# One diagonal mask taken by VectorE, the other masks made smaller, and routing slots and shared rows handled elsewhere

## The chip, the cores and the metric

The kernel runs on one core of a Trainium2 chip. The metric is the device time of one execution in microseconds: 2230.12 us before the change, the median of 3 runs (2229.45 to 2231.81). It works with five engines that run side by side and wait for each other by semaphores: TensorE (PE, matmuls; PEld is its weight load), VectorE (DVE), ScalarE (ACT), GpSimd (POOL) and SyncE (SP, which issues transfers).

## The reference

Sixteen sequences of 256 tokens with 128 features pass through six blocks, each behind a layer norm and added to the stream x:

```
x = x + 0.5 * L0_ffn(norm(x))    # full attention, then a mixture of 8 experts, one per token
x = x + L0_attn(norm(x))         # causal attention with ALiBi
x = x + 0.5 * L0_ffn(norm(x))    # the same weights again
x = x + 0.5 * L1_ffn(norm(x))    # two of 8 experts per token, and a shared expert
x = x + L1_attn(norm(x))         # attention in a band: 32 keys back, 31 ahead
x = x + 0.5 * L1_ffn(norm(x))

# causal:   scores = where(key > query, -big, scores - slope * (key - query)); softmax over keys
# L1_ffn:   flat = hidden.reshape(-1, d); top_v, top_i = top_k(softmax(flat @ gate_W.T), 2)
#           out = 0.5 * shared(flat) / 8 + 0.5 * sum over the two of gate * expert(flat)
```

All attention blocks have 16 heads of 8 features.

## The kernel before

The program is a row of phases with a barrier between them: attention 0 (full), experts, attention 2 (16 causal items, then 16 full ones), experts, a routing phase with the shared expert, experts, attention 6 (band), experts with 32 shared blocks in front, and a last phase that adds the expert outputs and stores x. An item is one sequence.

**An attention phase** (`attention_phase`) is a software pipeline written out by hand: every engine runs through `bodies`, and in a body through eight steps u = 0 to 7, one for each pair of heads. In body i TensorE writes the first scores of item i-2 (`first`, queries on the partitions) and the second scores of items i-3 and i-4 (`second`, keys on the partitions), sums values, projects, transposes. The first scores serve only to find each row's maximum (`first_maximum` on VectorE). There is one pair of PSUM banks for them, `first_ps`: step u+1 of `first` waits on `first_max`, which VectorE raises when it has read step u. ScalarE takes the exponentials of the second scores. POOL cuts the queries and keys of item i into three bf16 parts (`cut`, lines 973 to 976), and SP sends them to HBM and back.

A causal item's masks come from TensorE, as a product of a mask with the identity that opens the PSUM group: two matmuls of 256 columns ahead of the first scores and two ahead of the second (`masks`, line 1273); a band item's are those of line 1275.

**Routing** follows five and six bodies behind (`Route`): VectorE normalises the rows, TensorE gives logits, VectorE chooses experts (`choices`) and turns counts into slots (`take_slots`): a product `placed` (L664), a sum `slot` (L672) and a cast to integers `s_idx` (L684). POOL then scatters the rows to their experts' regions in HBM (`scatter`, L702) and writes row names (`name_rows`, L714). In attention 2 and 0 the full items are routed, in attention 6 the band items. Where in a body these parts stand on VectorE is written out by hand (lines 1234 to 1260).

**An expert phase** (`moe_phase`) runs over blocks of 128 rows: SP loads a block, TensorE transposes it, multiplies up and down, ScalarE and VectorE take the middle, VectorE copies the result to `y` (L1652) and POOL scatters it to `outs`. In the last such phase 32 shared blocks come first, with rows that a name table sends to a third part of `outs`.

**The last phase** (`final_phase`) loads three parts of `outs` for each pair of tiles and adds them to x on VectorE: four products with gates (L1796) and one with a constant (L1801); SP stores x.

## Time and profile before

The profiled execution took 2230.55 us; its span from the first to the last instruction is 2228.8 us. The stages, from a table of busy times by stretch:

| stretch, us | stage | PE busy | DVE busy | POOL busy | a body or block |
|---|---|---|---|---|---|
| 15.9 to 355 | attention 0, full | 238.9 | 258.6 | 146.2 | 15.0 to 15.7 us, routed 17.1 |
| 530 to 690 | attention 2, causal items | 157.5 of 160 | 105.4 | 42.3 | 16.5 us |
| 760 to 960 | attention 2, full items | 163.6 of 200 | 178.2 | 97.1 | 15.6 us, routed 17.1 |
| 1640 to 1780 | attention 6, band, routed | 124.0 of 140 | 117.3 | 66.5 | 19.5 us |
| 1975 to 2190 | experts behind the shared blocks | 208.0 of 215 | 91.3 | 72.8 | |
| 2196 to 2228 | last phase | 0 of 32 | 25.6 | 0 | 1.7 us a pair of tiles |

Busy time tells how full an engine is; what bounds a stage shows in the timeline, in brackets behind an instruction: how long its engine stood idle before it, and which instruction ended that.

### The profile page before, as it was taken

The numbers are of one execution on the slowest core, as the hardware profiler recorded it, in microseconds if no ns is written. First come the engines' busy times: TensorE is split into PE (matmuls) and PEld (weight loads), VectorE is DVE, ScalarE is ACT, GpSimd is POOL, SyncE is SP. The second block draws the span as 40 slices with busy tenths as digits, with TensorE's granted clock in tenths as the row PEclk, the third lists the DMA queues.
The fourth block names the chain that finished last, engine by engine and source line by source line (L and its number), as shares of the span: only waits on it lengthen the run. The fifth ranks groups of instructions, "written<-read, shape, count | busy, mean of one in ns | idle before, by whom it ended". The sixth has DMA issues, their size and how long they took to land. (4 is left out here: it accounts for less than half of the span.)

```text
span 2228.8 us, 52504 instructions
## 1 busy us (share of the span) xinstructions
PE 1807.1 (81%) x18974; PEld 1349.5 (61%) x19000; DVE 1358.6 (61%) x3967; ACT 1066.9 (48%) x1898; POOL 845.8 (38%) x1156
## 2 busy tenths in 40 slices
PE   2788785949999988875879979994988994999991
PEld 1344445925555544443878869991445542999991
DVE  4799963226666789985228834444688874234445
ACT  1677662415655677764336634441444442234440
POOL 4445523432222444542336723332244434333330
PEclk9899987969999999998889989995999996999996
DMA  5455411234444344330224211113444421111115
GB/s 136 105 152 139 125 51 50 59 89 101 107 105 104 93 104 107 95 94 22 58 66 114 87 50 50 49 43 101 98 118 112 114 81 51 42 49 50 49 48 158
DMA packets 221221, 190.96 MB, mean 86 GB/s; under 512 B 26129, under 2 KB 195217, under 8 KB 220826
## 3 DMA queue, kind: packets, MB, share of 16 engines
q1 hardware_dynamic: 193112, 150.69, 26.9%
q0 software_dynamic: 14208, 29.52, 4.0%
q10 hardware_dynamic: 13650, 7.41, 1.1%
q8 instruction: 158, 2.59, 0.5%
q14 instruction: 93, 0.76, 0.1%
HBM read 102.94 MB, written 88.88 MB: 86 GB/s over the span
## 5 line engine op out<-in xcount | busy, mean ns | idle before, releaser
L1003 ACT ACTIVATE prob<-ps 128x1024 f32<-128x1024 f32 (+2 forms) x512 | 454.4, 887 | 316.4 <-PE ps L1308 313.6
L1139 DVE TENSOR_REDUCE m<-ps 128x4 f32<-128x1024 f32 (+1 forms) x384 | 417.0, 1086 | 127.1 <-PE ps L1290 119.0
L1705 POOL DMA_INDIRECT outs<-y,x_in x252 | 241.8, 960 | 473.3 <-DVE y L1652 472.7
L1737 PE MATMUL ps<-xT,ws 128*128 128x128 f32 x2896 | 363.6, 277 | 4.1 <-ACT xT L1673 2.0
L1737 PEld LDWEIGHTS ps<-xT,ws 128*128 128x128 f32 x2896 | 351.6, 194 | 3.5 <-issue 1.1
L1639 DVE TENSOR_TENSOR hidT<-sg,ps 128x512 f32<-128x512 f32 x174 | 119.7, 688 | 296.1 <-ACT sg L1661 296.1
L1753 PE MATMUL ps<-w,hidT 128*128 (+1 forms) x2016 | 267.0, 276 | 1.2 <-DVE hidT L1639 1.2
L1290 PE MATMUL ps<-k,q 48*128 48x256 bf16 (+2 forms) x2304 | 192.5, 257 | 77.7 <-DVE m L1139 69.8
L1326 PE MATMUL ps<-prob,v 128*32 128x256 f32 (+4 forms) x4608 | 251.4, 338 | 0.3
L1753 PEld LDWEIGHTS ps<-w,hidT 128*128 128x128 f32 x2016 | 245.6, 192 | 1.7 <-issue 1.6
L1661 ACT ACTIVATE sg<-ps 128x512 f32<-128x512 f32 x174 | 103.9, 597 | 273.8 <-PE ps L1737 273.8
L1290 PEld LDWEIGHTS ps<-k,q 48*128 48x128 bf16 (+1 forms) x2304 | 67.8, 96 | 223.3 <-DVE m L1139 114.6
L1308 PE MATMUL ps<-q,k 55*128 55x256 bf16 (+2 forms) x2304 | 186.3, 249 | 13.1 <-DMA q<-mT 5.8
L1137 DVE TENSOR_REDUCE m<-ps 128x2 f32<-128x256 f32 (+1 forms) x256 | 130.7, 553 | 103.9 <-PE ps L1290 103.9
L1326 PEld LDWEIGHTS ps<-prob,v 128*32 128x32 f32 x4608 | 125.5, 111 | 63.7 <-issue 23.1
L1275 PE MATMUL ps<-mask,idb 128*128 128x320 bf16 x512 | 118.4, 314 | 38.4 <-DVE m L1139 31.3
L1652 DVE COPY y<-ps 128x128 f32<-128x128 f32 x252 | 72.3, 287 | 118.8 <-PE ps L1757 116.5
L1308 PEld LDWEIGHTS ps<-q,k 55*128 55x128 bf16 x2304 | 83.3, 95 | 96.8 <-issue 63.4
L1745 PE MATMUL ps<-idf,x_in 128*128 128x128 f32 x252 | 71.0, 282 | 60.6 <-DMA x_in<-rows 60.6
L1273 PE MATMUL ps<-mask,idb 128*128 128x256 bf16 x512 | 102.6, 283 | 20.3 <-DVE m L1137 15.0
L1646 DVE COPY ws<-w 128x512 f32 x220 | 92.0, 420 | 38.6 <-issue 28.4
L1666 ACT ACTIVATE hidT<-ps 128x512 f32<-128x512 f32 x78 | 46.6, 598 | 98.3 <-PE ps L1737 94.6
(300 smaller groups left out, 3032.6 us busy)
## 6 DMA issues: line engine op xcount, KB each, us to landing
parts<-part SPq DMA_DIRECT2D x128, 192.0 KB
q<-parts SPq DMA_DIRECT2D x128, 192.0 KB, 3.4
k<-parts SPq DMA_DIRECT2D x128, 192.0 KB, 4.3
x_in<-rows SPq DMA_DIRECT2D x252, 66.0 KB, 1.9
parts<-part SPq DMA_DIRECT2D x128, 128.0 KB
parts<-part SPq DMA_DIRECT2D x128, 64.0 KB
w<-in_w SPq DMA_DIRECT2D x16, 384.0 KB
A<-outs ACTq DMA_DIRECT2D x48, 128.0 KB, 3.3
```

Source lines behind the costliest of these rows:

```text
L1003: nc.scalar.activation(prob[:, unit % 4, :, 0:width], second_ps[:, :, 0:width], ACT.Exp, scale=SCALE).then_inc(exp_done.sem, 1)
L1137: ins = nc.vector.reduce_max(m[:, qt, :, u], first_ps[:, :, at:at + kind.keys[qt][1]], AX)
L1139: ins = nc.vector.reduce_max(m[:, :, :, u], first_ps[:, :, 0:kind.first_width].rearrange("p h (t k) -> p t h k", t=2), AX)
L1275: nc.tensor.matmul(ps[:, h, 0:kind.width], c.idb[:, :], c.mask[:, at:at + kind.width], start=True, stop=False)
L1290: ins = nc.tensor.matmul(first_ps[:, h, at:at + count], c.q[half, r, u, qt * P:(qt + 1) * P], c.k[half, r, u, lo:lo + count], start=kind.f ...
L1308: ins = nc.tensor.matmul(second_ps[:, h, at:at + count], c.k[half, r, u, kt * P:(kt + 1) * P], c.q[half, r, u, lo:lo + count], start=kind. ...
L1326: ins = nc.tensor.matmul(pv_ps[32 * h:32 * h + 32, to:to + count], c.v[:, g % VDEEP, kt, 4 * j + h, :], prob[:, (2 * j + h // 2) % 4, h % ...
L1639: nc.vector.tensor_tensor(hidT[:, (i + 1) % 2, :], sg[:, (i + 1) % 2, :], up_ps[(i + 1) % 2][1], ALU.mult).then_inc(hid_done.sem, 1)
L1661: ins = nc.scalar.activation(sg[:, (i + 1) % 2, :], up_ps[(i + 1) % 2][0], ACT.Silu)
L1705: nc.gpsimd.indirect_dma_start(out=c.outs[:, :], out_offset=bass.IndirectOffsetOnAxis(ap=x_in[:, i % TURN, D:D + 1].bitcast(I32), axis=0), ...
L1737: ins = nc.tensor.matmul(up[w][:, f * P:(f + 1) * P], weights[:, f * P:(f + 1) * P], xT[:, (i + 1) % 4, :], start=bool(layer), stop=bool(l ...
L1753: ins = nc.tensor.matmul(y_ps[i % 2], hidT[:, i % 2, f * P:(f + 1) * P], c.w[:, bass.ds(e * stride + (ups * FF + f * D), D)], start=f == 0 ...
```

## The change

- Causal first scores (`first_maximum`, `first`): of the two diagonal blocks TensorE masks only the second one (two matmuls of 128 columns). For the first, VectorE adds the mask while it takes the maximum: `tensor_tensor_reduce` for each head of the pair, which becomes two instructions, the operation and a read of its accumulator.
- Causal second scores (`second`): the masks are four matmuls of 64 x 64 (`quarters`) instead of two of 128 x 128.
- Slots: the sum of the slots writes integers itself, the cast is gone; parts 1 to 3 of `take_slots` stand behind the maximum of step 1 in the next body; the scatter follows a body later in the code, and `name_rows` and `normalise` wait for an older scatter.
- Shared blocks: VectorE adds their result to x from PSUM; they aren't scattered, no names are written for them, and the last phase adds two parts, eight pairs deep.

```diff
@@ -277,13 +278,11 @@
...
-    if 6 <= i < 6 + SHARED_PIECES:
-        rows = TOKENS // SHARED_PIECES
-        at = (i - 6) * rows
-        sp.dma_start(c.rows[SHARED + at:SHARED + at + rows, :], t["shared_rows"][at:at + rows, :]).then_inc(c.prefilled, 16)
...
@@ -533,8 +532,9 @@
             return
         dve.wait_ge(self.rs_steps.sem, self.rs_steps.after(b))
+        if begun(b - self.deep):
+            dve.wait_ge(*self.sent(b - self.deep))
         if begun(b - 2):
-            dve.wait_ge(*self.sent(b - 2))
             if self.layer:
                 dve.wait_ge(self.shared_out.sem, self.shared_out.after(b - 2))
@@ -669,7 +669,8 @@
                 nc.vector.tensor_tensor(self.at_next[:, :, :], self.ex[:, r, :, :], chosen[1], ALU.mult)
                 nc.vector.reduce_sum(self.sum[:, :], self.ex[:, r, :, :], AX)
             for k in range(self.k):
-                ins = nc.vector.reduce_sum(self.slot[:, :, k], self.placed[:, k, :, :], AX)
+                with nc.allow_low_precision(reason="one whole number and zeros are added"):
+                    ins = nc.vector.reduce_sum(self.idx[:, r, :, k], self.placed[:, k, :, :], AX)
             ch.step(ins)
         if part == 3 and self.layer:
@@ -681,7 +682,6 @@
             ch.step(nc.vector.scalar_tensor_tensor(gates[:, :, 1], self.ex_next[:, :], 0.25, self.over_sum[:, :],
                                                    ALU.mult, ALU.mult))
         if part == self.slot_parts - 1:
-            ch.step(nc.vector.tensor_copy(self.idx[:, r, :, 0:self.k], self.slot[:, :, 0:self.k]))
             ch.end()
@@ -977,6 +976,8 @@
                 split.end()
             for i in bodies:
+                if routed(i - 7):
+                    routed(i - 7).scatter(nc, pool, (i - 7) % SEQS, (i - 7) % DEEP)
                 if routed(i - 5):
                     routed(i - 5).rsqrt(nc, pool, (i - 5) % SEQS)
                 if alive(i + 1) and i not in (0, 1):
@@ -986,8 +987,7 @@
                 if i in (0, 1):
                     run_of(i + 1).f.rsqrt(nc, pool, (i + 1) % SEQS)
                 if routed(i - 6):
-                    routed(i - 6).name_rows(nc, pool, (i - 6) % SEQS, (i - 6) % DEEP, 1)
-                    routed(i - 6).scatter(nc, pool, (i - 6) % SEQS, (i - 6) % DEEP)
+                    routed(i - 6).name_rows(nc, pool, (i - 6) % SEQS, (i - 6) % DEEP, DEEP)
             rt = routed(items - 1)
             for b in range(SEQS - rt.deep, SEQS):
@@ -1134,7 +1134,12 @@
                 if kind.causal:
                     for qt in range(2):
                         at = kind.first_at[qt]
-                        ins = nc.vector.reduce_max(m[:, qt, :, u], first_ps[:, :, at:at + kind.keys[qt][1]], AX)
+                        if kind.causal and qt == 0:
+                            for h in range(2):
+                                nc.vector.tensor_tensor_reduce(masked[:, h, :], first_ps[:, h, 0:P], c.after[:, :], 1.0,
+                                                               -BIG, ALU.add, ALU.max, m[:, 0, h, u:u + 1])
+                        else:
+                            ins = nc.vector.reduce_max(m[:, qt, :, u], first_ps[:, :, at:at + kind.keys[qt][1]], AX)
                 else:
                     ins = nc.vector.reduce_max(
@@ -1234,6 +1239,8 @@
                         first_maximum(i - 2, u)
                     if u == 0 and alive(i):
                         normalise(i)
+                    if u == 1:
+                        take_slots(i - 7, 1, 2, 3)
                     if u == 2:
                         choices(i - 6, 0)
                         if alive(i - 5):
@@ -1255,9 +1262,6 @@
                         take_slots(i - 6, 0)
                         if alive(i - 4):
                             divide_out(i - 4)
-                        take_slots(i - 6, 1)
-                    if u == 7:
-                        take_slots(i - 6, 2, 3, 4)
             dve.wait_ge(last.slots.sem, last.slots.after(SEQS - 1))
             blocks_of.fill(nc, dve)
@@ -1265,15 +1269,20 @@
         def _(pe):
             reader = {}
+            def quarters():
+
+                for low in range(2):
+                    for h in range(2):
+                        rows, to = slice(HALF * h, HALF * h + HALF), slice(HALF * low, HALF * low + HALF)
+                        out = second_ps[to, h, :].rearrange("p (b q) -> p b q", b=2)[:, :, 0:P]
+                        nc.tensor.matmul(out, c.idb[rows, rows], spread(c.halves[rows, low, :], 2, 1), start=True,
+                                         stop=False)
+
             def masks(kind, ps, at):
                 for h in range(2):
-                    if kind.causal:
-                        out = ps[:, h, :].rearrange("p (b q) -> p b q", b=2)[:, :, 0:P]
-                        nc.tensor.matmul(out, c.idb[:, :], spread(c.mask[:, at:at + P], 2, 1), start=True, stop=False)
-                    else:
-                        nc.tensor.matmul(ps[:, h, 0:kind.width], c.idb[:, :], c.mask[:, at:at + kind.width], start=True,
-                                         stop=False)
+                    nc.tensor.matmul(ps[:, h, 0:kind.width], c.idb[:, :], c.mask[:, at:at + kind.width], start=True,
+                                     stop=False)
             def first(g, u):
@@ -1282,7 +1291,10 @@
                     pe.wait_ge(operands_in.sem, operands_in.after(g))
                 if 8 * g + u > 0:
                     pe.wait_ge(first_max.sem, first_max.after(g, u))
-                if not kind.full:
+                if kind.causal:
+                    for h in range(2):
+                        nc.tensor.matmul(first_ps[:, h, 2 * P:3 * P], c.idb[:, :], c.after[:, :], start=True, stop=False)
+                if kind.band:
                     masks(kind, first_ps, MASK_AT[kind.name][0])
                 for qt, lo, count, at in kind.first_pieces:
@@ -1300,7 +1312,9 @@
                         pe.wait_ge(cleared[r].sem, cleared[r].after(0))
                 if 8 * g + u > 0:
                     pe.wait_ge(exp_done.sem, exp_done.after(g, u))
-                if not kind.full:
+                if kind.causal:
+                    quarters()
+                if kind.band:
                     masks(kind, second_ps, MASK_AT[kind.name][1])
                 for kt, lo, count, at in kind.second_pieces:
@@ -1644,12 +1658,17 @@
                     if i >= 0:
                         dve.wait_ge(up_done.sem, up_done.after(i))
                     nc.vector.tensor_copy(ws[:, b % 3, w, :], up_weights(expert, w, b)).then_inc(staged[w].sem, 1)
-                if alive(i):
+                if 0 <= i < shared:
                     dve.wait_ge(down_done.sem, down_done.after(i))
-                    if i >= 4:
-                        dve.wait_ge(*moved(y_out, i - 4))
-                    nc.vector.tensor_copy(y[:, i % 4, :], y_ps[i % 2]).then_inc(y_taken.sem, 1)
+                    nc.vector.scalar_tensor_tensor(c.X[:, i, :], y_ps[i % 2], 0.25 / E, c.X[:, i, :], ALU.mult,
+                                                   ALU.add).then_inc(y_taken.sem, 1)
+                elif alive(i):
+
+                    dve.wait_ge(down_done.sem, down_done.after(i))
+                    if i - shared >= 4:
+                        dve.wait_ge(*moved(y_out, i - shared - 4))
+                    nc.vector.tensor_copy(y[:, (i - shared) % 4, :], y_ps[i % 2]).then_inc(y_taken.sem, 1)
         @block.scalar
...
         def _(pool):
-            for i in range(blocks):
+            for i in range(shared, blocks):
                 pool.wait_ge(y_taken.sem, y_taken.after(i))
                 nc.gpsimd.indirect_dma_start(
                     out=c.outs[:, :],
                     out_offset=bass.IndirectOffsetOnAxis(ap=x_in[:, i % TURN, D:D + 1].bitcast(I32), axis=0),
-                    in_=y[:, i % 4, :], in_offset=None).then_inc(y_out[i % 4].sem, 16)
-            for b in range(blocks - 4, blocks):
+                    in_=y[:, (i - shared) % 4, :], in_offset=None).then_inc(y_out[(i - shared) % 4].sem, 16)
+            for b in range(blocks - shared - 4, blocks - shared):
                 pool.wait_ge(*moved(y_out, b))
@@ -1761,13 +1782,13 @@
 def final_phase(nc, c, t, n):
...
         ph = Phase(nc, ctx, n, c.stale)
-        y = c.A[:, 0:6 * deep, :].rearrange("p (r k t) d -> p r k t d", r=deep, k=3)
-        landed = [ph.count(f"landed{r}", 16 * 3) for r in range(deep)]
-        added = ph.chain("added", 3)
+        y = c.A[:, 0:4 * deep, :].rearrange("p (r k t) d -> p r k t d", r=deep, k=2)
+        landed = [ph.count(f"landed{r}", 16 * 2) for r in range(deep)]
+        added = ph.chain("added", 2)
...
                     act.wait_ge(added.sem, added.after(b - deep))
-                for k in range(3):
...
@@ -1796,9 +1817,8 @@
                         ins = nc.vector.scalar_tensor_tensor(x, y[:, r, k, tile, :], c.gates[:, 2 * b + tile, k:k + 1],
                                                              x, ALU.mult, ALU.add)
                     added.step(ins)
-                    dve.wait_ge(added.sem, added.so_far(b))
-                x = c.X[:, 2 * b:2 * b + 2, :]
-                added.step(nc.vector.scalar_tensor_tensor(x, y[:, r, 2, :, :], 0.25 / EXPERTS, x, ALU.mult, ALU.add))
+                    if k == 0:
+                        dve.wait_ge(added.sem, added.so_far(b))
                 added.end()
```

VectorE in a routed full body, from the maximum of step 5 on (`placed`, `s_idx`: slots; `m`: maxima; `mb`: their cast; `o`: divided outputs). Before:

```order
L1139 TENSOR_REDUCE m<-ps 128x4
L654 TENSOR_TENSOR place_2b<-ps,run 128x16
L658 TENSOR_TENSOR run<-ps,run 128x8
L1178 RECIPROCAL rden<-ps 128x32
L1180 TENSOR_TENSOR o<-ps,rden 128x256
L664 TENSOR_TENSOR placed_2b<-place_2b,best_2b 128x16
L1139 TENSOR_REDUCE m<-ps 128x4
L672 TENSOR_REDUCE slot_2b<-placed_2b 128x2
L684 CAST s_idx_2b<-slot_2b 128x2
L1125 CAST mb<-m 128x32
L1139 TENSOR_REDUCE m<-ps 128x4
L454 TENSOR_SCALAR A<-X,mv_2b,rs_2b 128x128 x2
```

and now:

```order
L1144 TENSOR_REDUCE m<-ps 128x4
L654 TENSOR_TENSOR place_2b<-ps,run 128x16
L658 TENSOR_TENSOR run<-ps,run 128x8
L1183 RECIPROCAL rden<-ps 128x32
L1185 TENSOR_TENSOR o<-ps,rden 128x256
L1144 TENSOR_REDUCE m<-ps 128x4
L1125 CAST mb<-m 128x32
L1144 TENSOR_REDUCE m<-ps 128x4
L453 TENSOR_SCALAR A<-X,mv_2b,rs_2b 128x128 x2
L1144 TENSOR_REDUCE m<-ps 128x4
L664 TENSOR_TENSOR placed_2b<-place_2b,best_2b 128x16
L673 TENSOR_REDUCE s_idx_2b<-placed_2b 128x2
```

Product and sum have moved behind the second maximum of the next body, and the cast is gone.

TensorE in the causal stage, from a step's first scores on (`mask,idb`, `after,idb` and `halves,idb`: masks). Before:

```order
L1273 MATMUL ps<-mask,idb 128x2x128 x2
L1290 MATMUL ps<-k,q 128x128 x6
L1273 MATMUL ps<-mask,idb 128x2x128 x2
L1308 MATMUL ps<-q,k 128x128 x6
L1378 MATMUL ps<-nT,wqkv 128x256 x2
L1388 MATMUL ps<-wqkv,nT 128x128 x2
```

and now:

```order
L1296 MATMUL ps<-after,idb 128x128 x2
L1302 MATMUL ps<-k,q 128x128 x6
L1278 MATMUL ps<-halves,idb 64x2x128 x4
L1322 MATMUL ps<-q,k 128x128 x6
L1392 MATMUL ps<-nT,wqkv 128x256 x2
L1402 MATMUL ps<-wqkv,nT 128x128 x2
```

The first masks are half as wide, the second ones are four quarters; nothing changes its place.

VectorE at the start of the causal stage (`masked,m<-ps,after`: mask and maximum; `m`: read of the accumulator). Before:

```order
L412 BN_STATS stats_2a<-X 128x6 x2
L417 BN_AGGR mv_2a<-stats_2a 128x2 x2
L1137 TENSOR_REDUCE m<-ps 128x2 x2
L454 TENSOR_SCALAR n_2a<-X,mv_2a,rs_2a 128x128 x2
L1137 TENSOR_REDUCE m<-ps 128x2 x8
```

and now:

```order
L411 BN_STATS stats_2a<-X 128x6 x2
L416 BN_AGGR mv_2a<-stats_2a 128x2 x2
L1139 ISA masked,m<-ps,after 128x128
L1139 ISA m 128x1
L1139 ISA masked,m<-ps,after 128x128
L1139 ISA m 128x1
L1142 TENSOR_REDUCE m<-ps 128x2
```

The first of the two reductions of a step has become four instructions.

## Rows read from the trace of the kernel before

**Rows 1.** Causal and full stage: window, its length, busy us (instructions) of each engine.
```profile
530.00:690.00 160.00, 157.53 (x2118) 91.86 (x2117) 105.41 (x261) 93.47 (x154) 42.30 (x48) 1.00 0.42 105
760.00:960.00 200.00, 163.64 (x1954) 97.13 (x1955) 178.19 (x384) 142.14 (x211) 97.09 (x173) 0.98 0.40 102
```

**Rows 2.** VectorE timeline, routed full body: start, us, line, out<-in [idle<-releaser].
```profile
860.63 1.23 DVE L1139 TENSOR_REDUCE m<-ps 128x4 f32<-128x1024 f32 x1
...
862.78 0.59 DVE L664 TENSOR_TENSOR placed_2b<-place_2b,best_2b 128x16 f32<-128x16 f32 x1
...
863.30 1.21 DVE L1139 TENSOR_REDUCE m<-ps 128x4 f32<-128x1024 f32 x1
...
864.62 1.09 DVE L684 CAST s_idx_2b<-slot_2b 128x2 int32<-128x2 f32 x1
...
865.89 1.23 DVE L1139 TENSOR_REDUCE m<-ps 128x4 f32<-128x1024 f32 x1
```

**Rows 3.** The casts of the slots in the full stage: ns minimum/median/maximum.
```profile
L684 DVE CAST s_idx_2b<-slot_2b x16: 169/1089/1094, 828.4 to 1052.5; 128x2 int32<-128x2 f32 x16
```

**Rows 4.** POOL timeline at the same place.
```profile
864.53 1.15 POOL L976 TENSOR_TENSOR part<-rest,part 128x512 bf16<-128x512 f32 x1
```

**Rows 5.** VectorE timeline, full body without routing.
```profile
778.39 1.22 DVE L1139 TENSOR_REDUCE m<-ps 128x4 f32<-128x1024 f32 x1
779.64 0.43 DVE L1125 CAST mb<-m 128x32 bf16<-128x32 f32 x1
780.19 1.23 DVE L1139 TENSOR_REDUCE m<-ps 128x4 f32<-128x1024 f32 x1
```

**Rows 6.** Band stage: the first product's ns, and VectorE's timeline.
```profile
L664 DVE TENSOR_TENSOR placed_6a<-place_6a,best_6a x16: 165/1049/1061, 1625.8 to 1874.0; 128x16 f32<-128x16 f32 x16
...
1667.04 0.16 DVE L664 TENSOR_TENSOR placed_6a<-place_6a,next_6a 128x16 f32<-128x16 f32 x1
1667.12 0.81 DVE L1139 TENSOR_REDUCE m<-ps 128x4 f32<-128x640 f32 x1
```

**Rows 7.** TensorE timeline at that place.
```profile
1668.09 0.43 PE L1275 MATMUL ps<-mask,idb 128*128 128x320 bf16 x2 [1.08 <-DVE m L1139]
```

**Rows 8.** POOL timeline, end of the band stage.
```profile
1876.28 0.20 POOL L714 COPY rows_6a<-token 128x16 int32<-128x16 int32 x1 [1.38 <-DMA rows<-rows_6a,s_idx_6a]
```

**Rows 9.** TensorE timeline, one period of the causal stage.
```profile
564.01 0.86 PE L1326 MATMUL ps<-prob,v 128*32 128x256 f32 x16
...
564.80 0.39 PE L1273 MATMUL ps<-mask,idb 128*128 128x256 bf16 x2
...
566.67 0.38 PE L1273 MATMUL ps<-mask,idb 128*128 128x256 bf16 x2 [0.25 <-DVE m L1137]
...
572.65 0.39 PE L1273 MATMUL ps<-mask,idb 128*128 128x256 bf16 x2
...
575.25 0.38 PE L1273 MATMUL ps<-mask,idb 128*128 128x256 bf16 x2
...
583.21 0.38 PE L1273 MATMUL ps<-mask,idb 128*128 128x256 bf16 x2 [0.25 <-DVE m L1137]
```

**Rows 10.** Single masks and maxima of the causal stage: ns minimum/median/maximum.
```profile
L1273 PE MATMUL ps<-mask,idb x512: 269/273/421, 480.0 to 768.4; 128*128 128x256 bf16 x171
...
L1137 DVE TENSOR_REDUCE m<-ps x256: 394/554/685, 481.1 to 747.7; 128x2 f32<-128x256 f32 x128
```

**Rows 11.** VectorE timeline of the causal stage.
```profile
560.36 0.42 DVE L396 SCALAR_TENSOR_TENSOR X<-y_in_2a,X 128x256 f32<-128x256 f32 x1
...
561.50 0.99 DVE L1137 TENSOR_REDUCE m<-ps 128x2 f32<-128x256 f32 x2
...
565.50 1.02 DVE L1137 TENSOR_REDUCE m<-ps 128x2 f32<-128x256 f32 x2 [0.24 <-PE ps L1290]
```

**Rows 12.** VectorE timeline, first and last additions of the last phase.
```profile
2198.66 1.26 DVE L1796 SCALAR_TENSOR_TENSOR X<-A,gates,X 128x128 f32<-128x128 f32 x4 [14.70 <-DMA A<-outs]
...
2226.10 0.42 DVE L1801 SCALAR_TENSOR_TENSOR X<-A,X 128x256 f32<-128x256 f32 x1
```

More of the change, by code:

```diff
@@ L474, in __init__ @@
         self.others = ph.sb("others", [P, 2, E])
[L475 removed]
+        self.place = ph.sb("place", [P, 2, E])
         self.placed, self.at_next = ph.sb("placed", [P, 2, 2, E]), ph.sb("at_next", [P, 2, E])
         self.over_sum, self.ex_next = ph.sb("over_sum", [P, 2]), ph.sb("ex_next", [P, 2])
[L478 removed]
+        self.choice_parts, self.slot_parts = (7, 4) if layer else (3, 3)
         self.idx = ph.sb("s_idx", [P, deep, 2, 2], I32)
@@ L487, in __init__ @@
         self.counted = ph.count("counted", 1)
-        self.slots = ph.chain("slots", 7 if layer else 5)
+        self.slots = ph.chain("slots", 6 if layer else 4)
         self.named, self.doubled = ph.count("named", 1), ph.count("doubled", 1)
@@ L723, in scatter_shared @@
             sp.wait_ge(self.shared_out.sem, self.shared_out.after(b - 1))
-        if isinstance(b, int) and b == 0:
-            sp.wait_ge(self.c.prefilled, 16 * (1 + SHARED_PIECES))
         dst = self.c.rows[bass.ds(b * (2 * P) + SHARED, 2 * P), 0:D].rearrange("(t p) d -> p t d", t=2)
@@ L832, in attention_phase @@
         prob = ph.sb("prob", [P, 4, 2, 512])
+        masked = ph.sb("masked", [P, 2, P], BF16)
         oT = ph.sb("oT", [P, GROUPS, SEQ])
@@ L875, in alive @@
             return 0 <= g < items
-        bodies = range(-1, items + 6)
+        bodies = range(-1, items + 7)
         @block.sync
@@ L1686, in load @@
                 if b < shared:
-                    at = SHARED + b * P
+                    sp.dma_start(x_in[:, b % TURN, 0:D], c.rows[SHARED + b * P:SHARED + (b + 1) * P, 0:D]).then_inc(
+                        x_landed[b % TURN].sem, 16)
                 else:
                     at = sp.value_load(c.table[0:1, 0, b - shared:b - shared + 1], min_val=0, max_val=SLOTS - P)
-                sp.dma_start(x_in[:, b % TURN, :], c.rows[bass.ds(at, P), :]).then_inc(x_landed[b % TURN].sem, 16)
-            sp.wait_ge(c.prefilled, 16 * (1 + SHARED_PIECES))
+                    sp.dma_start(x_in[:, b % TURN, :], c.rows[bass.ds(at, P), :]).then_inc(x_landed[b % TURN].sem, 16)
+            sp.wait_ge(c.prefilled, 16)
             for i in range(-5, blocks):
@@ L1697, in _ @@
                         sp.wait_ge(x_turned.sem, x_turned.after(i - 3))
-                        sp.wait_ge(*moved(y_out, i - 3))
+                    if i - 3 >= shared:
+                        sp.wait_ge(*moved(y_out, i - 3 - shared))
                     load(i + 5)
@@ L1780, in _ @@
                     act.wait_ge(added.sem, added.after(b - deep))
-                for k in range(3):
+                for k in range(2):
                     at = k * TOKENS + b * 2 * P
@@ L1890, in lay_out @@
                            band(0, 0, 160, P).T, band(96, P, 160, P).T], axis=1)
+    halves = np.stack([np.concatenate([causal.T[HALF * low:HALF * low + HALF]] * 2) for low in range(2)], axis=1)
     def thirds(x):
@@ L1920, in lay_out @@
     pads[:, D] = (DUMP + np.arange(2 * EXPERTS * P)).astype(np.int32).view(f32)
-    shared_rows = np.zeros((TOKENS, ROW), f32)
-    shared_rows[:, D] = (2 * TOKENS + np.arange(TOKENS)).astype(np.int32).view(f32)
     out = {
-        "token": token, "pads": pads, "shared_rows": shared_rows,
+        "token": token, "pads": pads,
         "x": i["L0_attn_x"].reshape(-1, D), "bc": bc, "col": col, "wqkv": wqkv, "wo": wo, "gw": gw, "w0": w0, "w1": w1,
         "b0": biases, "idf": ident, "idb": half(ident),
-        "pick": half(pick.reshape(P, FF)), "tri": half(q[:, None] < q[None, :]), "mask": half(mask), "qpos": half(qpos), "kpos": half(kpos),
+        "pick": half(pick.reshape(P, FF)), "tri": half(q[:, None] < q[None, :]), "mask": half(mask), "after": half(causal), "halves": half(halves), "qpos": half(qpos), "kpos": half(kpos),
     }
```

11 lines of the change are left out of this document (6 added, 5 removed).

## Prediction

> **What bounds the kernel now.** I read the table of stages first, then the timeline of each engine inside a steady body of each attention stage, then the waits, then the last 30 us. In the causal stage TensorE is busy 157.5 of 160 us, in the full stage behind it 163.6 of 200 while VectorE has 178.2 [rows 1]: the one is TensorE's, the other VectorE's. Both are tied by one loop, since the first scores have a single pair of PSUM banks: TensorE writes a step's scores, VectorE takes its maxima, then TensorE may write the next step. In the expert phases TensorE has 208 of 215 us (table of stages), so what the change spares POOL and SP there lies beside matmuls and I cost it at nothing.
>
> **Removed and moved: the slots.** In a full body with routing [rows 2] a product of 16 columns (L664) takes 0.59 us and a cast of two columns (L684) 1.09, though elsewhere such a cast takes 0.17 [rows 3]. The cast starts at 864.62 and ends at 865.71, just where POOL's subtraction ends (864.53 + 1.15) [rows 4]: something that both engines need is held. Nine of the sixteen casts of each full stage are of the long kind, those of bodies in which POOL still cuts. They lie in the loop: from maximum to maximum it is 2.67 us (860.63 to 863.30) and 2.59 (to 865.89). The change folds the cast into the sum before it and puts product and sum behind the second maximum of the next body, when POOL's cut is over. Then the maximum of 863.30 can start at 862.78, 0.52 earlier, and the next one comes as in a body without routing, 1.80 later (778.39 to 780.19) [rows 5] instead of 2.59: 0.79. That is 1.31 a body, and 2 x 9 x 1.31 = 23.6 us. The moved pair costs some 0.4 in its new place; there TensorE projects the outputs and VectorE waits for it, so I count nothing; uncovered it would be 18 x 0.4 = 7.
>
> In the band stage the product takes 1.05 us in most bodies [rows 6], and TensorE waits 1.08 for the maximum behind it [rows 7]. Nine bodies make 9.7. At its end POOL waits 1.38 for the scatter before it [rows 8], which it no longer does: 1.4, together 11.1. Where nothing is held (seven bodies a stage), the cast still takes 0.17 [rows 3]; of 3 x 7 x 0.17 = 3.6 I count half, 2, since part of it lies between waits. POOL's list of instructions keeps its order, only its waits move, so its rsqrt steps come no later.
>
> **Causal stage, TensorE.** A period is 16.54 us (566.67 to 583.21) in eight steps; the one that projects q, k and v takes 2.60 (572.65 to 575.25), the others 1.99 on average [rows 9]. A pair of masks of 256 columns takes 0.39 and one of them 0.27 [rows 9, 10], so 256 columns stream in some 0.11. The first masks halve: -0.11 a step. The second become four quarters of 256 columns in four different corners of the array: -0.11 if they stream beside each other, +0.22 one by one. Sixteen value matmuls of 256 columns in strips of the array take 0.86, 0.05 each, half of what one alone streams [rows 9]; so I take them as beside each other, less something for two more weight loads, -0.08. TensorE's own step becomes 1.80, the long one 2.41.
>
> **Causal stage, VectorE.** The loop now: mask at 564.80, maxima from 565.50 (0.70 later), 1.02 long, next mask 0.15 later at 566.67: 1.87 [rows 9, 11]. The second of the two reductions takes 0.685 [rows 10], so the first, of 256 columns, adds 1.02 - 0.685 = 0.34. Four instructions stand in its place: twice a masked maximum of 128 columns and a read of its accumulator. No row has such a pair. From 512 to 256 columns a reduction falls from 685 to 394 ns, 0.29; so with 128 columns the first would add 0.34 - 0.145 = 0.20. For the read I take a small instruction's start to start, 0.08 (1667.04 to 1667.12) [rows 6]: 0.28 a pair, +0.22 in all. The loop becomes 1.87 - 0.11 + 0.22 = 1.98, over TensorE's 1.80: VectorE sets the step. The maxima then last 1.24, and with the update of x, which holds VectorE from 560.36 to 561.50 [rows 11] (0.08 of it under the maximum before), that step takes 1.24 + 1.06 = 2.30. Sum: 2.41 + 2.30 + 6 x 1.98 = 16.59, 0.05 more than now; over some 15 periods +1. In general it is 2.73 + 7 x loop. Bounds of the pair: 0.20, when the read hides wholly (loop 1.82, 15.5, -16 us), and 0.58, a 256-column scalar_tensor_tensor (0.42) and a small instruction's 0.16 [rows 6, 12] (loop 2.58, 21.0, +66). I keep 0.28, since its rows read the same PSUM tile with the same engine.
>
> The Trainium skill, "VectorE: DVE Perf Modes", section on the trn2 errata, prices a PSUM-source instruction at 120 cycles and an SBUF one at 58, plus one per element. As an estimate from it the pair is 0.26 + 0.06 = 0.32, the loop 2.06, the stage +9 and the total 2196; no run here shows a pair yet.
>
> **The last phase.** Of each of 16 block pairs the addition of the third term goes, 0.42 [rows 12], with a third of the loads: 6.7 us. The four products of 1.26 stay in line. The 32 shared blocks now add into x straight from PSUM; VectorE has 91 of 215 us there, so that hides.
>
> **Sum** against the profiled execution, 2230.55 us (1.75 over its span, 0.4 over the median 2230.12): 2230.6 - 23.6 - 11.1 - 2 - 6.7 + 1 = 2188.
>
> **Rivals.** (a) *The stall is handed on.* What waited was the first instruction of its kind that met POOL's cut. Now that is the cast of the maxima: without routing it shows 0.43 against 0.17 [rows 3, 5]. If it stalls longer than that, half of the full stages' gain goes: 2188 + 12 = 2200. For it: it will start 0.5 to 1 us earlier, inside the cut. Against it: the body without routing, whose order at this place is the one that the change makes, takes its 1.80 with that stall in it [rows 5]. The Trainium skill, "SBUF — State Buffer", section "Who interferes with whom", says that a cast or copy in a two-port mode and a GpSimd instruction shut each other out for a whole instruction, and a product of two SBUF operands waits for GpSimd reads. By that rule the cast of the maxima is next in line; the trace agrees with the rule (865.71 against 865.68).
>
> (b) *VectorE's loop eats everything.* Place: the causal stage; mechanism: the accumulator read waits for its instruction to drain, so that a pair costs its full lengths one behind the other. From 0.48 a pair the loop is 2.38, the period 19.4, and 15 x 2.9 = 43 us takes all gains; at 0.58 the total is 2187 + 66 = 2253, slower. Against it: the neighbours of [rows 6] start 0.08 apart, though each lasts 0.16.
>
> (c) *The quarters go one by one.* Then a second mask costs +0.22: a step 2.10 on TensorE, the long one 2.71; 2.71 + 2.30 + 6 x 2.10 = 17.6, +1.1 x 15 = 16: 2203. The value matmuls speak against it.
>
> (d) *The read is free and VectorE keeps up*: -16 instead of +1: 2171.
>
> **Chances.** Forecast 0.55, (a) 0.15, (b) 0.11 (slower than before in some 0.08 of it), (c) 0.08, (d) 0.11. The range runs from 2165, somewhat under (d), to 2215, over (a) and (c) with 10 us of a dearer pair; it leaves out (b) and odds. A measurement of this kernel tells about 0.2% (4.5 us) from no change: faster 0.9, same 0.02, slower 0.08.
>
> **What would show it.** In the full stages the period of a routed body falls from 17.1 us (table of stages) to about 15.8 and no cast lasts 1.09; in the band stage TensorE's wait of 1.08 is gone. In the causal stage TensorE's waits for VectorE appear in most steps, and the period stays near 16.6; a pair of masked maximum and read adds 0.28 to the chain. The four quarters together take about 0.3. The last phase takes 21 us instead of 28 between VectorE's first and last instruction. The forecast is wrong if a pair costs over 0.4, or if another instruction of VectorE lasts over 1 us beside POOL's cut.

## The result and the profile after

The changed kernel takes 2171.34 us (median of 4 runs, 2163.49 to 2173.77) against 2230.97 for the one before (2229.45 to 2233.75): a ratio of 0.9725, with a 95% interval of 0.9698 to 0.9753. The forecast was 2188 us, with a range of 2165 to 2215. The range held; the sum came about by terms that missed on both sides, and the table shows which. Each row is the time between two marks that both traces have (the cast of the row maxima into `mb`, L1125, once an item; VectorE's last copy of the experts; its first and last addition in the last phase). A period, or the length of a body, is the time from one cast into `mb` to the next.

| stretch, from mark to mark | before, us | after, us | measured | forecast |
|---|---|---|---|---|
| attention 0, full items | 256.4 | 248.9 | -7.5 | -11.8 |
| attention 2, full items | 270.6 | 263.7 | -6.9 | -11.8 |
| attention 2, causal items | 249.6 | 236.9 | -12.7 | +1 |
| attention 6, band | 283.0 | 265.5 | -17.5 | -9.7 |
| last experts with the shared blocks | 346.4 | 345.0 | -1.4 | -1.4 |
| experts and routing between the attentions | 719.0 | 717.3 | -1.7 | -2 |
| gap ahead of the last additions | 14.7 | 11.6 | -3.1 | 0 |
| last additions | 27.9 | 20.0 | -7.8 | -6.7 |

A row holds an us or two that is not the change's: in some bodies of the attention stages TensorE ran part of the time at 1.2 instead of 2.4 GHz, and not in the same ones in each trace. In that of before the bodies from 279.6 and 829.4 us took 19.1 and 18.4 us at a mean granted clock of 0.73 and 0.88 of full speed, in that of after the one from 958.3 took 19.0 at 0.73. The lengths of single bodies told below are of bodies at full clock, unless a clock is named.

**Full stage.** VectorE's timeline of one routed body of attention 0 in the kernel after, beside what [rows 2] show of before:

```profile
190.58 0.45 DVE L1125 CAST mb<-m 128x32 bf16<-128x32 f32 x1
...
194.00 0.17 DVE L664 TENSOR_TENSOR placed_0a<-place_0a,best_0a 128x16 f32<-128x16 f32 x1
194.20 0.17 DVE L673 TENSOR_REDUCE s_idx_0a<-placed_0a 128x2 int32<-128x16 f32 x1
194.87 1.23 DVE L1144 TENSOR_REDUCE m<-ps 128x4 f32<-128x1024 f32 x1 [0.50 <-PE ps L1302]
...
206.23 1.22 DVE L1144 TENSOR_REDUCE m<-ps 128x4 f32<-128x1024 f32 x1
207.48 0.18 DVE L1125 CAST mb<-m 128x32 bf16<-128x32 f32 x1
208.03 1.23 DVE L1144 TENSOR_REDUCE m<-ps 128x4 f32<-128x1024 f32 x1 [0.36 <-PE ps L1302]
```

The product and the sum are short, the long cast is gone, and from the eighth maximum to the next one pass 1.80 us (206.23 to 208.03), as forecast; before it was 2.59. The moved pair hides where it stands now: behind it VectorE still waits 0.50 for scores. Yet the body takes 16.90 (190.58 to 207.48). What TensorE waited for in attention 0 before (first fence) and after (second) says why; the columns are the waiting instruction, what it waited for, us in total, times, longest:

```profile
PE ps L1290 <- DVE m L1139: 41.8, 58, 2.1
...
PE ps L1308 <- DMA q<-mT: 2.3, 3, 1.0
```

```profile
...
PE ps L1302 <- DVE m L1144: 29.0, 35, 2.1
PE ps L1322 <- DMA q<-mT: 9.3, 11, 1.4
...
```

The waits for VectorE's maxima fell by 13 us (and 5.8 for their cast went) and another one rose by 7: the second scores wait for the transfer that puts the row maxima (mT) into q. (The wait for `oT` from ScalarE rose by 3.5, from 1.4 to 4.9.) The timeline of that chain, in the same body of the kernel after (POOL, ACT, SP's list of transfers, TensorE):

```profile
191.08 1.16 POOL L975 TENSOR_TENSOR part<-rest,part 128x512 bf16<-128x512 f32 x1
...
191.55 0.37 ACT L1028 ACTIVATE mT<-ps 16x256 bf16<-16x256 bf16 x1 [0.58 <-PE ps L1356]
...
192.27 3.88 SPq L903 DMA_DIRECT2D parts<-part  x6
...
196.19 0.51 SPq L940 DMA_DIRECT2D q<-mT  x1
...
197.95 0.39 PE L1322 MATMUL ps<-q,k 55*128 55x256 bf16 x4 [1.40 <-DMA q<-mT]
```

The maxima are ready at 191.92, but SP's list has the six stores of the cut parts first; those wait for POOL's last cut (192.24) and take 3.88 us to issue, so the maxima leave at 196.19 and TensorE stands 1.40 us. That is a theory from one trace; e4 tests it. The order was the same before the change, in a body of attention 0:

```profile
211.15 3.31 SPq L904 DMA_DIRECT2D parts<-part  x6
...
214.50 0.54 SPq L941 DMA_DIRECT2D q<-mT  x1
```

**Causal stage.** VectorE and TensorE in one step, after [rows 9, 11]:

```profile
578.83 0.29 DVE L1139 CUSTOM_DVE_ANT_0 masked<-ps,after 128x128 bf16<-128x128 f32 x1 [0.72 <-PE ps L1302]
579.04 0.08 DVE L1139 DVE_READ_ACCUMULATOR2_ANT m<- 128x1 f32 x1
579.04 0.28 DVE L1139 CUSTOM_DVE_ANT_0 masked<-ps,after 128x128 bf16<-128x128 f32 x1
579.25 0.08 DVE L1139 DVE_READ_ACCUMULATOR2_ANT m<- 128x1 f32 x1
579.25 0.69 DVE L1142 TENSOR_REDUCE m<-ps 128x2 f32<-128x512 f32 x1
```

```profile
578.24 0.28 PE L1296 MATMUL ps<-after,idb 128*128 128x128 bf16 x2
578.44 0.34 PE L1302 MATMUL ps<-k,q 54*128 54x128 bf16 x6
578.71 0.30 PE L1278 MATMUL ps<-halves,idb 64*64 64x256 bf16 x4
578.95 0.34 PE L1322 MATMUL ps<-q,k 55*128 55x128 bf16 x6
579.22 0.86 PE L1340 MATMUL ps<-prob,v 128*32 128x256 f32 x16
580.01 0.28 PE L1296 MATMUL ps<-after,idb 128*128 128x128 bf16 x2
```

From one masked maximum to the next pass 0.21 us: the read of the accumulator starts together with the next instruction and adds nothing that these starts show (no run has the masked maximum without its read). VectorE's loop is 0.59 (578.24 to 578.83) + 1.11 + 0.07 = 1.77 us and just level with TensorE's step, 1.77 to 1.86 in six of the eight steps (the other two take 2.12 and 2.41). The four quarters take 0.30 in all, 0.24 up to the next scores, where the two whole masks took 0.33:

```profile
567.26 0.39 PE L1273 MATMUL ps<-mask,idb 128*128 128x256 bf16 x2
567.59 0.34 PE L1308 MATMUL ps<-q,k 55*128 55x128 bf16 x6
```

The period is 15.42.

**Band stage and last phase.** Between VectorE's eighth maximum of a band body and its cast of the maxima stood 1.38 us of slot instructions and of the floors that bound the maxima from below (L1122): 1726.33 to 1727.71. Now it is 0.44. Before, then after:

```profile
1725.52 0.81 DVE L1139 TENSOR_REDUCE m<-ps 128x4 f32<-128x640 f32 x1
...
1727.71 0.19 DVE L1125 CAST mb<-m 128x32 bf16<-128x32 f32 x1
```

```profile
1704.71 0.81 DVE L1144 TENSOR_REDUCE m<-ps 128x4 f32<-128x640 f32 x1
1705.56 0.37 DVE L1122 TENSOR_SCALAR m<-m,bc 128x16 f32<-128x16 f32 x2
1705.96 0.18 DVE L1125 CAST mb<-m 128x32 bf16<-128x32 f32 x1
```

TensorE's waits of 1.08 [rows 7] and 0.16 (for the cast) are gone, and a body takes 18.04 instead of 19.50. The additions of the last phase, after [rows 12]:

```profile
2148.59 4.99 DVE L1817 SCALAR_TENSOR_TENSOR X<-A,gates,X 128x128 f32<-128x128 f32 x16 [11.62 <-DMA A<-outs]
...
2159.79 8.84 DVE L1817 SCALAR_TENSOR_TENSOR X<-A,gates,X 128x128 f32<-128x128 f32 x30
```

### The profile page after: what moved, and what is told of

Read it like the earlier page. It is cut to its first block and busy times, and to the rows that moved or that the text cites. A ratio compares the mean times of both kernels' runs of the same rounds, so it can differ in the third digit from the quotient of the medians.

```text
span 2170.9 us, 53199 instructions
## 1 busy us (share of the span) xinstructions
PE 1781.5 (82%) x19230; PEld 1346.1 (62%) x19256; DVE 1328.1 (61%) x4271; ACT 1064.5 (49%) x1898; POOL 814.8 (38%) x1124
## 5 line engine op out<-in xcount | busy, mean ns | idle before, releaser
L1726 POOL DMA_INDIRECT outs<-y,x_in x220 | 210.6, 957 | 506.2 <-DVE y L1671 505.6
L1671 DVE COPY y<-ps 128x128 f32<-128x128 f32 x220 | 62.9, 286 | 119.2 <-PE ps L1778 116.9
L1139 DVE CUSTOM_DVE_ANT_0 masked<-ps,after 128x128 bf16<-128x128 f32 x256 | 63.9, 287 | 78.9 <-PE ps L1302 78.9
L702 POOL DMA_INDIRECT rows<-rows_6a,s_idx_6a x64 | 64.0, 999 | 93.0 <-DVE gates L682 78.3
```

The lines of the kernel that those rows point to most:

```text
L1726: nc.gpsimd.indirect_dma_start(out=c.outs[:, :], out_offset=bass.IndirectOffsetOnAxis(ap=x_in[:, i % TURN, D:D + 1].bitcast(I32), axis=0), ...
```

## Experiments

Times are medians; ratios are to the kernel before, run beside them, with the 95% interval behind them. Where periods are told, they are from mark to mark (L1125 or its like). The intervals of e2 and e3 overlap with the changed kernel's (0.9698 to 0.9753), so there the period decides and not the total.

**e1: the slots alone**, on the kernel before: the hunks of the diff on `take_slots`, the scatter and their waits, nothing else.

```
+                    if u == 1:
+                        take_slots(i - 7, 1, 2, 3)
...
-                        take_slots(i - 6, 1)
-                    if u == 7:
-                        take_slots(i - 6, 2, 3, 4)
```

> The kernel before with the slots' part of the change alone (product and sum in the second step of the next body, the cast folded into the sum, the scatters' waits moved); masks, shared blocks and last phase as before. Theory 1, from the trace of the changed kernel: the stages gain what they gained there: about 7 us in the first full stage, 7 in the second, 17 in the band stage, 3 in the drains: 2231 - 34 = 2197, with a full body of about 16.4 us and a causal period unchanged at 16.54. Theory 2, the prediction's: 1.31 us for each of 18 full bodies and 1.2 for each of nine band bodies: 2231 - 37 = 2194, with a full body of 15.8. The totals lie close together, the bodies' periods tell them apart.

Measured: 2198.44 us, ratio 0.9847 (0.9822 to 0.9872). The stages gained what they gain in the whole change: attention 0 246.6, the full items of attention 2 263.3, band 265.7, last experts 344.5; the causal period stayed 16.53. In attention 0 routed full bodies took 15.96 to 16.5 and TensorE waited 7.4 us for q<-mT. So theory 1: all of the full and the band stages' gain is the slots', and the part missing in the full stages is missing without the new masks too.

**e2: TensorE masks both first blocks again** (quarters kept):

```
-                        nc.tensor.matmul(first_ps[:, h, 2 * P:3 * P], c.idb[:, :], c.after[:, :], start=True, stop=False)
+                        out = first_ps[:, h, :].rearrange("p (b q) -> p b q", b=2)[:, :, 0:P]
+                        nc.tensor.matmul(out, c.idb[:, :], spread(c.after[:, :], 2, 1), start=True, stop=False)
...
-                        if kind.causal and qt == 0:
...
+                        ins = nc.vector.reduce_max(m[:, qt, :, u], first_ps[:, :, at:at + kind.keys[qt][1]], AX)
```

> The changed kernel, but with TensorE masking both diagonal blocks of the first scores (256 columns instead of 128 a mask) and VectorE taking both maxima by plain reductions; the quarters stay. Theory 1: TensorE's own work still sets the causal step and VectorE's pair is cheap (0.21 us start to start): each of seven steps gets 0.11 longer, the period goes from 15.42 to about 16.2 and the kernel from 2171 to about 2182. Theory 2: VectorE's loop sets the step: its maxima get 0.09 shorter and the mask 0.11 longer, so the period moves by under 0.2 and the kernel by under 3 us.

Measured: 2178.28 us (0.9753, 0.9725 to 0.978), causal period 15.98: 0.56 more, 0.08 a step. Between the two theories and nearer to the first. Counted from first scores to first scores, five of the eight steps got 0.10 or 0.11 longer, as theory 1 says, and three 0.02 at most. In those three TensorE or its weight load waits in the changed kernel as well, for VectorE's maxima (0.4), for `oT` (0.3) and for the exponentials (0.2).

**e3: whole second masks** (the quarters undone):

```
-                    quarters()
+                    at = MASK_AT[kind.name][1]
+                    for h in range(2):
+                        out = second_ps[:, h, :].rearrange("p (b q) -> p b q", b=2)[:, :, 0:P]
+                        nc.tensor.matmul(out, c.idb[:, :], spread(c.mask[:, at:at + P], 2, 1), start=True, stop=False)
```

> The changed kernel, but with the second scores masked by two whole matmuls of 128 x 128 over 256 columns instead of four quarters. Theory 1: TensorE's own work sets the causal step and the quarters save 0.09 us of it: the period goes from 15.42 to about 16.0, the kernel from 2171 to about 2180. Theory 2: VectorE's loop, which the second masks are not in, sets the step: period 15.4 to 15.6, kernel within 3 us of 2171.

Measured: 2176.42 us (0.9744, 0.9714 to 0.9775), period 15.96: the quarters are worth 0.54 a period, 0.08 a step, as theory 1 says and as the forecast had them. Taking back either mask edit costs 0.54 or 0.56 of the 1.11 us.

**e4: the row maxima's transfer ahead of the stores** on SP:

```
-                if alive(i - 1):
-                    store_parts(i - 1)
                 if alive(i - 3):
                     sp.wait_ge(mT_taken.sem, mT_taken.after(i - 3))
...
+                if alive(i - 1):
+                    store_parts(i - 1)
```

> The changed kernel, but in SP's list of each body the transfer of the row maxima (mT to q) stands ahead of the six stores of the cut parts instead of behind them. Theory 1: the gain missing in the full stages went into a new wait: the maxima's transfer is issued some 5 us after the cast, because the six stores (3 to 3.9 us of issue) stand before it and these wait for POOL's cut; then TensorE waits 0.9 us a body for q. Ahead of them the wait of TensorE for that transfer (9.3 us in the first full stage, 11.5 in the second) falls to under 2 us each, the bodies go from 16.4 to about 15.9 us and the kernel from 2171 to about 2160. Theory 2: the missing gain is the stall beside POOL's cut, handed on to the cast of the maxima and to others; then the order of SP's list changes nothing, bodies stay at 16.4 and the kernel within 3 us of 2171. If the stores are what is short, it gets slower.

Measured: 2159.22 us (0.9663, 0.9637 to 0.9689; the interval lies wholly under that of the changed kernel). Eight routed full bodies in a row take 15.96 in each of the two stages, the full items 245.1 and 254.6. TensorE's waits in attention 0 and SP's list in a body of this kernel:

```profile
PE ps L1302 <- DVE m L1144: 35.1, 53, 2.1
PE ps L1383 <- DVE A L453: 33.3, 3, 20.5
PE ps L1422 <- DVE o L1185: 5.9, 13, 1.2
...
```

```profile
189.49 0.37 ACT L1028 ACTIVATE mT<-ps 16x256 bf16<-16x256 bf16 x1 [0.59 <-PE ps L1356]
...
189.89 0.51 SPq L938 DMA_DIRECT2D q<-mT  x1
190.50 4.24 SPq L903 DMA_DIRECT2D parts<-part  x6
```

No wait for q<-mT is left in the table, and VectorE, busy 105.2 of 111.7 us in seven such bodies, bounds them again. Theory 1 is shown: what was missing had become a wait behind six stores in SP's list. But the order is worth something of its own too. Of the 12.9 us that the full items gain over the changed kernel, 5.6 lie in the eighteen routed bodies; most of the rest lies in the bodies ahead of these, which route little or nothing (the first three of attention 2 take 14.83, 14.64 and 14.68 instead of 15.59, 16.55 and 15.69, and before the change 15.59, 16.57 and 15.63). No run has this order on the kernel before.

**e5: VectorE masks both blocks**, on e4 (`after` becomes zeros beside the causal block, TensorE has no first mask):

```
-                        nc.tensor.matmul(first_ps[:, h, 2 * P:3 * P], c.idb[:, :], c.after[:, :], start=True, stop=False)
...
+                        for h in range(2):
+                            n = kind.keys[qt][1]
+                            ins = nc.vector.tensor_tensor_reduce(
+                                masked[:, 2 * qt + h, 0:n], first_ps[:, h, at:at + n], c.after[:, 2 * P - n:2 * P], 1.0, -BIG,
+                                ALU.add, ALU.max, m[:, qt, h, u:u + 1])
```

> The kernel of e4 (row maxima's transfer ahead of the stores), and in the causal stage VectorE masks and takes the maxima of both blocks of first scores (a pair of 128 columns and a pair of 256 a step), so that TensorE has no first mask at all and four first-score matmuls instead of six. Theory 1: in the changed kernel TensorE's work (1.85 us a step) and VectorE's loop (0.59 from mask to maxima, 1.11 of maxima, 0.07 to the next mask: 1.77) are nearly level. TensorE loses 0.21 a step; VectorE loses the same 0.21 ahead of the maxima and pays some 2 x 0.35 for the pair of 256 in place of the reduction's 0.69: its loop is about 1.65, TensorE's step 1.64, the causal period goes from 15.42 to about 14.5 and the kernel from 2159 to about 2146. Theory 2: a masked maximum of 256 columns is paid in full, about 0.5 each: the loop becomes 1.9 and the period 16, the kernel about 2167.

Measured: 2147.55 us (0.9617, 0.9594 to 0.964): faster than both kernels. The period is 14.92, half of the fall that theory 1 gave. The masked maximum of 256 columns takes 0.35 from start to start:

```profile
583.89 0.29 DVE L1139 CUSTOM_DVE_ANT_0 masked<-ps,after 128x128 bf16<-128x128 f32 x1 [0.74 <-PE ps L1298]
...
584.31 0.42 DVE L1139 CUSTOM_DVE_ANT_0 masked<-ps,after 128x256 bf16<-128x256 f32 x1
...
584.66 0.42 DVE L1139 CUSTOM_DVE_ANT_0 masked<-ps,after 128x256 bf16<-128x256 f32 x1
585.00 0.08 DVE L1139 DVE_READ_ACCUMULATOR2_ANT m<- 128x1 f32 x1
```

and now TensorE waits for VectorE (0.71 at the period's end), so the bound has changed sides. Five of the eight steps fell by 0.12 to 0.22, counted as in e2, and the three in which VectorE also normalises, takes statistics or divides rose by 0.07 to 0.11: they hold the half of the fall that is missing. Some 8 us of the total are the edit's: in the two traces 13 periods at full clock give 6.7, and the stage's first body, at a granted clock of 0.50 in both, 1.6 (19.69 to 18.06). The other 4 are not, as far as the traces tell: 4.4 lie in one causal body, 20.37 us in e4's trace and 15.97 here, with a mean granted clock of 0.67 there and 0.89 here (the last column but two; e4, then e5):

```profile
508.20:528.60 20.40, 19.82 (x230) 11.54 (x230) 11.20 (x50) 9.88 (x16) 4.34 (x5) 0.67 0.34 86
```

```profile
504.20:520.10 15.90, 14.61 (x198) 8.18 (x198) 11.81 (x74) 9.79 (x17) 4.23 (x5) 0.89 0.41 109
```

**e6: the pair twice** (two more masked maxima a step, into a spare column):

```
-                            for h in range(2):
+                            for h in range(4):
+                                to = m[:, 0, h, u:u + 1] if h < 2 else spare[:, h:h + 1]
```

> The changed kernel with the suspected cost doubled: each causal step issues four masked maxima with their reads instead of two (the second two into a spare column that nothing reads). Theory 1: a masked maximum with its read costs 0.21 us from start to start, and VectorE's loop (1.77) is just under TensorE's step (1.85): 0.42 more makes VectorE the bound at 2.19 a step, the causal period goes from 15.42 to about 18.1 and the kernel from 2171 to about 2213. Theory 2: TensorE's work sets the step with room to spare on VectorE: period and kernel stay within 0.3 and 5 us.

Measured: 2215.24 us (0.9923, 0.9896 to 0.995); period 18.20. Seven steps of 0.42 make 2.9, and 2.78 came: the price of 0.21 and the missing slack are both confirmed.

**e7: the shared blocks alone**, on the kernel before: the hunks of the diff on the experts' phase and the last one, in short

```
+                    nc.vector.scalar_tensor_tensor(c.X[:, i, :], y_ps[i % 2], 0.25 / E, c.X[:, i, :], ALU.mult,
+                                                   ALU.add).then_inc(y_taken.sem, 1)
...
-            for i in range(blocks):
+            for i in range(shared, blocks):
...
-                for k in range(3):
+                for k in range(2):
```

> The kernel before with the shared blocks' part alone (added into x from PSUM, no scatter of them, two terms a block and eight buffers in the last phase). Theory 1, from the trace of the changed kernel: 7.8 us less in the last phase's additions, 3 less in the gap ahead of them and 1 in the experts: 2231 - 12 = 2219. Theory 2, the prediction's: the additions alone, 16 x 0.42 = 6.7: 2224.

Measured: 2217.72 us (0.9931, 0.9907 to 0.9955): 13 less. The profiled execution was the longest of its six (2228.43), so I read only its end (bodies of 20.05 and 19.27 us in it had a granted clock of 0.76 and 0.78): 11.64 from the last copy to the first addition, additions 19.64, last experts 346.2. The gap's 3 us thus belong to this part, and the experts' 1.4 do not (e1 has them).

**e8: the cast folded, nothing moved**, on the kernel before:

```
-                ins = nc.vector.reduce_sum(self.slot[:, :, k], self.placed[:, k, :, :], AX)
+                    ins = nc.vector.reduce_sum(self.idx[:, r, :, k], self.placed[:, k, :, :], AX)
...
-            ch.step(nc.vector.tensor_copy(self.idx[:, r, :, 0:self.k], self.slot[:, :, 0:self.k]))
```

> The kernel before with the cast of two columns folded into the sum, and nothing moved: product and sum stay in the last steps of the body, beside POOL's cut. Theory 1: the stall belongs to POOL's cut, and the next instruction of VectorE that needs what POOL holds takes it over: the cast of the maxima lasts about 1 us instead of 0.17, a full body stays at 17.0 to 17.1 and the kernel within 3 us of 2231. Theory 2: the stall belongs to the cast to int32 alone: a full body falls by 0.9 to about 16.2, and the kernel by 16 us to about 2215.

Measured: 2225.00 us (0.9966, 0.9952 to 0.9981); routed full bodies 17.04. POOL and VectorE at the end of a body:

```profile
210.73 0.15 DVE L673 TENSOR_REDUCE s_idx_0a<-placed_0a 128x2 int32<-128x16 f32 x1
210.83 1.15 POOL L976 TENSOR_TENSOR part<-rest,part 128x512 bf16<-128x512 f32 x1
210.84 1.18 DVE L1125 CAST mb<-m 128x32 bf16<-128x32 f32 x1
```

The cast of the maxima takes the stall over whole: it starts 0.01 after POOL's subtraction and ends when that does (211.98 and 212.02). Theory 1 for the mechanism. The total fell by 6 instead of under 3. In the traces the full items of attention 2 (267.6 against 270.6) and the band stage (279.3 against 283.0) are shorter. Of the first, 2.1 lie in two bodies of before's trace with a granted clock of 0.88 and 0.93 (18.43 and 17.80 us; 17.13 and 17.04 here). Of the second, which I had not counted, a steady body gives 0.2 (19.24 instead of 19.45 to 19.50): there the cast that went stood close ahead of the maxima's cast. The Trainium skill, "SBUF — State Buffer", section "Who interferes with whom", says that of a cast in a two-port mode and a GpSimd instruction the one that issues first shuts the other out for its whole length; 1.18 beside a subtraction of 1.15 on POOL that began 0.01 earlier agrees with it.

**e9: five buffers in the last phase**, on e4 (a single run):

```
-    deep = 8
+    deep = 5
```

> The kernel of e4 with five buffers in the last phase, as before the change, instead of eight (two terms a block stay). With eight, 8.87 us pass from VectorE's last copy of the experts to the first load of the last phase, and 11.7 to the first addition; before the change 11.49 and 14.7. Theory 1: the gap hangs on what stands in the last phase's set-up or loads that five and eight buffers differ in: with five it goes back towards 11.5. Theory 2: it hangs on the experts' phase or on the third term: it stays at 8.9, and the additions take 19 to 21 us.

Measured: 2157.93 us; 8.86 to the first load, 11.55 to the first addition, additions 19.98. Theory 2: the number of buffers is worth nothing that this run can tell, and what shortened the gap by 2.6 us (the third term, or the shared blocks' missing scatters) stays open.

**e10: moved, not folded**, on e4 (a single run):

```
-                        take_slots(i - 7, 1, 2, 3)
+                        take_slots(i - 7, 1, 2, 3, 4)
...
+            ch.step(nc.vector.tensor_copy(self.idx[:, r, :, 0:self.k], self.slot[:, :, 0:self.k]))
```

> The kernel of e4 with the cast of two columns kept, but moved with the product and the sum behind the second maximum of the next body. Theory 1: away from POOL's cut the cast takes 0.17 us and what was saved in the full stages is the move's: a full body stays within 0.2 of 15.96. Theory 2: the fold is what saved it, and the cast stalls wherever it stands: a cast of about 1.1 us and a body of about 17.

Measured: 2157.54 us, full bodies 15.96, all 64 slot casts 0.16 to 0.17:

```profile
L684 DVE CAST s_idx_0a<-slot_0a x16: 168/169/170, 127.7 to 336.7; 128x2 int32<-128x2 f32 x16
```

Theory 1: the move away from POOL's cut is the gain, and the fold adds nothing that this run can tell.

## Why the prediction held, and which of its steps did not

**The slots in the full stages: right stall, wrong bound behind it.** The two stalls of [rows 2 to 4] went, and the maximum comes 1.80 after the one before, as worked out from [rows 5]. The step that failed is the last one, where 1.31 us of VectorE's loop became 1.31 us of the body. Measured were 0.7 a body (17.11 to a mean of 16.4): the stores and the transfer of the maxima, which I never put on the path, took over. In the trace of before that transfer already stood behind the stores, and the table of waits had 2.3 us for it in attention 0. With the order turned (e4) VectorE bounds the body again and it takes 15.96, 1.15 less than before, near the 15.8 of the forecast.

**Rival (a), the stall handed on, had the right amount for the wrong reason.** It priced the full stages at half, and a routed body gave about half (0.7 of 1.31). But in the changed kernel the maxima's cast lasts 0.18 to 0.47 in these bodies, and the handing on shows in full (1.18) only when nothing is moved (e8).

**The causal stage: one price too high.** The pair was taken at 0.28 and costs 0.21, the low bound of 0.20 almost; what I counted for the read does not show in the starts. Then VectorE's loop is 1.77 and not 1.98, TensorE's step, which I had at 1.80, keeps the bound in most steps (five of eight by e2), and the period is 15.42: rival (d), with 15.5. The forecast's own mechanism, VectorE setting the step, did not come; (d) had a chance of 0.11. The estimate of 0.32 from the Trainium skill ("VectorE: DVE Perf Modes", section on the trn2 errata) lies further off, and the trace decides. Rival (c) is out (e3), and (b) did not come: only the doubled price, 0.42 a pair (e6), takes back 44 of the 60 us.

**The band stage: the mechanism right, the term too small.** 9.7 was TensorE's one long wait. The slot instructions also stood between the eighth maximum and the cast, so a steady body fell by 1.46 instead of 1.08, and the three bodies that only route at the end by 0.52 each: 9 x 1.46 + 3 x 0.52 = 14.7. Most of the other 2.8 of the 17.5 lies in two bodies of before's trace, 20.94 and 20.69 us at a granted clock of 0.62 and 0.92 (after, 19.29 at 0.68 and 18.04 at full clock), and is not the change's. POOL's 1.4 behind the stage came as worked out.

**The last phase**: 7.8 instead of 6.7, because the addition that went cost more than its own 0.42: where no load holds it, a pair of tiles takes 1.18 (8.84 for 30 products) instead of 1.63, 7.3 for sixteen pairs, and the waits for loads are 0.5 shorter. Another 3.1 came in a gap that I had not looked at.

So 2188 missed 2171 by three terms that were too small (causal 13.7, band 7.8, last phase 4.2) and one too large (full stages 9.2). The range held because it reached down to (d), which came true. That the total meets (d)'s 2171 as well is luck: the causal stage gave 3.3 less than (d)'s 16, and the other misses, 12.0 on one side and 9.2 on the other, make that up.

## What to carry to other kernels

When a stall goes, follow each transfer that the next step needs back to its issue, and read what stands before it in that engine's list: here six stores, 3.9 us of issue together, held a small transfer that the critical step waited for, and turning two blocks of code was worth more than half a percent. Take a stall away by moving the work out of the other engine's long instruction (a body fell to 16.4, with e4's order to 15.96); folding alone handed it to the next instruction (e8: 17.04). Where two engines are level to within a tenth of a microsecond, read every step by itself: the next edit (e5) shortened the five steps that TensorE's work had set and lengthened the three in which VectorE has more to do. And before two traces are compared by stage, look at the granted clock of each body.

## What the runs showed that was not expected

- The read of VectorE's accumulator (0.08) is recorded with the same start as the next instruction: a masked maximum of 128 columns costs 0.21 from start to start, one of 256 columns 0.35, though each is recorded as 0.29 and 0.42.
- A reduction that writes int32 takes 0.17 us, as the one that writes float32 did with a cast of 0.17 behind it.
- From the last copy of the experts to the first load of the last phase pass 8.9 us in the kernels that have the shared blocks' part and 11.5 in the others, the same in every run of a kind, with all engines idle but for one scatter (0.95).
- TensorE's granted clock differs between runs within the attention stages: the second causal body took 20.37 us at a mean of 0.67 (e4) and 15.97 at 0.89 (e5), 4.4 us apart where the edit between them gives 0.5 a body.
